# Types added from PSUM by VectorE, and sort marks made ahead of a wait, in a four-layer graph kernel

**Trace summary.** How to read it: one execution, slowest core, us unless ns; L and a number is a source line. 1 busy time by engine, 2 the same in 40 slices (tenths; PEclk the granted TensorE clock), 3 DMA queues, 4 the chain that set the end, 5 groups by cost and what they waited for, 6 DMA issues and landing times.

```text
span 5847.4 us, 72052 instructions
## 1 busy us (share of the span) xinstructions
PE 3476.4 (59%) x22522; PEld 2166.9 (37%) x22523; DVE 3979.3 (68%) x5453; ACT 1904.9 (33%) x2559; POOL 3886.9 (66%) x2523
## 2 busy tenths in 40 slices
PE   1322222222216567774336777889999977777777
PEld 1322222222202222223332222444444456666666
DVE  5799888898849989996998999162211054444444
ACT  1000000000014479994447998200111132222223
POOL 0488888888888889998888999403344055555553
PEclk6555555555557789996559999999999989898888
DMA  9522222222249933436993443767566633333343
GB/s 410 173 1 1 1 1 1 1 1 1 1 122 354 331 96 102 113 91 211 313 292 102 107 106 89 250 226 263 200 226 239 233 99 101 100 98 98 98 98 73
DMA packets 516365, 792.09 MB, mean 135 GB/s; under 512 B 293293, under 2 KB 428060, under 8 KB 478488
## 3 DMA queue, kind: packets, MB, share of 16 engines
q1 hardware_dynamic: 345974, 746.55, 39.4%
q0 software_dynamic: 164128, 41.46, 8.4%
q10 hardware_dynamic: 6146, 2.68, 0.2%
HBM read 605.93 MB, written 165.26 MB: 132 GB/s over the span
## 4 chain that ended last, share of the span: by engine, by line
PE 27%; DVE 22%; issue 17%; POOL 15%; DMA 8%; ACT 4%; SPq 1%; DVEq 0%; POOLq 0%; ACTq 0%
PE PS L753 16%; POOL edge_weight_and_count L682 15%; DVE tiles L1745 7%; PE PS L1113 5%; DVE feature_major L1685 5%; DMA tiles<-edge_weight_and_count 4%; DVE tiles L1738 3%; DMA copies_then_records<-edge_count 3%; PE PS L1129 3%; DVE feature_major L2062 2%; ACT feature_major L1457 2%; DVE tiles L2053 1%; PE PS L930 1%; DVE tiles L2051 1%; DVE tiles L2052 1%
## 5 line engine op out<-in xcount | busy, mean ns | idle before, releaser
L703 POOL DMA_INDIRECT sorted_edges<-record_slot,place_slot x784 | 1636.7, 2088 | 274.4 <-issue 228.0
L682 POOL DMA_INDIRECT edge_weight_and_count<-weight_and_count,target x784 | 1236.3, 1577 | 448.0 <-issue 244.7
L741 POOL DMA_INDIRECT feature_major<-message_table,copies_then_records x576 | 643.6, 1117 | 644.3 <-PE PS L1113 280.1
L753 PE MATMUL PS<-tiles,node_major 128*128 128x448 f32 (+1 forms) x2100 | 814.7, 546 | 10.5 <-ACT node_major L1218 10.5
L797 PE MATMUL PS<-consts,key_slot 128*128 128x128 f32 x798 | 197.1, 425 | 1027.5 <-DVE target L1560 1023.9
L753 PE MATMUL PS<-tiles 128*64 128x392 f32 (+1 forms) x3200 | 631.3, 516 | 282.0 <-DVE tiles L1745 280.5
L1745 DVE SCALAR_TENSOR_TENSOR tiles<-tiles,copies_then_records 128x1568 f32<-128x1568 f32 (+1 forms) x400 | 697.6, 1777 | 13.7 <-ACT tiles L1323 13.3
L1685 DVE SCALAR_TENSOR_TENSOR feature_major<-tiles,s,feature_major 128x1600 f32<-128x1600 f32 (+3 forms) x384 | 679.3, 1842 | 37.9 <-ACT tiles L1279 37.7
L1113 PE MATMUL PS<-tiles,feature_major 128*128 128x128 f32 x2880 | 474.4, 311 | 264.1 <-ACT feature_major L1457 263.9
L2048 DVE TENSOR_TENSOR tiles<-lane_row,edges 128x1280 f32<-128x1280 f32 x144 | 214.8, 1492 | 607.0 <-PE PS L1113 607.0
L722 POOL DMA_INDIRECT paired_edges<-copies_then_records,edges x232 | 228.8, 986 | 508.7 <-issue 324.6
(11 more groups left out here) (356 smaller groups left out, 4990.3 us busy)
## 6 DMA issues: line engine op xcount, KB each, us to landing
tiles<-edge_weight_turned SPq DMA_DIRECT2D x72, 1568.0 KB, 8.4
tiles<-edge_count SPq DMA_DIRECT2D x72, 1568.0 KB, 7.7
tiles<-edge_weight_and_count SPq DMA_DIRECT2D x48, 1600.0 KB
edge_weight_and_count<-feature_major SPq DMA_DIRECT2D x48, 1568.0 KB, 39.4
copies_then_records<-edge_count SPq DMA_DIRECT2D x192, 392.0 KB, 3.2
tiles<-edge_weight_and_count SPq DMA_DIRECT2D x48, 1536.0 KB
feature_major<-types_and_sources SPq DMA_DIRECT2D x144, 384.0 KB, 4.5
edge_weight_turned<-copies_then_records SPq DMA_DIRECT2D x48, 768.0 KB
```

The source lines that it names most:

```text
L682: nc.gpsimd.indirect_dma_start(out=edge_d, out_offset=bass.IndirectOffsetOnAxis(ap=idx[:, s, a:a + 1], axis=0), in_=pay[:, s, a, :], in_of ...
L703: nc.gpsimd.indirect_dma_start(out=rec_d, out_offset=bass.IndirectOffsetOnAxis(ap=place_slot[:, s, a:a + 1], axis=0), in_=rec_slot[:, s, a ...
L741: nc.gpsimd.indirect_dma_start(out=msg[i % GATHERED][:, a, :], out_offset=None, in_=table_d, in_offset=bass.IndirectOffsetOnAxis(ap=rec[:, ...
L753: return nc.tensor.matmul(out_ap, lhsT, rhs, start=start, stop=stop)
```

**Starting point.**

| what | value |
|---|---|
| time, median of 3 | 5847.49 us |
| the profiled execution's own time, and its span | 5849.5 us, 5847.4 us |
| busy share of the span: PE, DVE, ACT, POOL | 59%, 68%, 33%, 66% |
| message rounds, 5200 to 5400 us: busy PE, DVE, ACT, POOL | 151.17, 87.33, 54.56, 116.20 us |
| same stretch: mean granted TensorE clock | 0.89 |
| 4740 to 5750 us: one-hot instructions (line 2048), one a round | 132, so 1010 / 132 = 7.65 us a round |
| same stretch: TensorE's scatter (line 1113) waiting for ScalarE's Relu (line 1457) | 249.3 us in 133 waits |

**Reference program.**

```python
# second layer: three steps of
w = segment_sum(edge_vals[:, None] * v_prev[src], dst, n)
alpha = sum(w * v_prev, axis=0)
new_v = w - alpha * v_prev - beta * v_prev2
beta = sqrt(sum(new_v * new_v, axis=0)); v = new_v / beta
...
# fourth layer
et = edge_emb_W[edge_type]
m = relu(concatenate([x[src], et], -1) @ msg_W.T + msg_b)
agg = segment_sum(m, dst, n) / clip(deg, 1)[:, None]
out = agg @ upd_W.T + upd_b
# then a layer norm of x + out
```

**Modification.** ScalarE's copy of the type sums from PSUM to SBUF is taken out, and VectorE's addition reads the sums in PSUM. The first fill of a round now waits for that addition (`types_added`). VectorE issues the addition of round i ahead of the one-hots of round i+2. In the second layer, `column_tiles` and `mark_sources` are issued ahead of the wait for `group_turned` and of the scaling of `H`; the part that reads the counts is a function of its own after the scaling.

```diff
--- before.py
+++ after.py
@@ -372,7 +372,6 @@
         type_rows = [P3[0:TYPE_ROWS, s * GA * TP // 2:(s + 1) * GA * TP // 2].bitcast(BF16) for s in range(RING)]
         bent_ring = [P3[:, (RING * GA // 2 + s * GH) * TP:(RING * GA // 2 + (s + 1) * GH) * TP].rearrange("p (b n) -> p b n", n=TP)
                      for s in range(2 * RING)]
-        type_sums = [H[:, s * GA * TP:(s + 1) * GA * TP] for s in range(RING)]
         type_rest, type_id = den[0:TYPE_ROWS, 512:640], den[0:TYPE_ROWS, 704:705]
         type_stack = den[0:TYPE_ROWS, 640:704].bitcast(BF16)
         assert RING * ring_words <= 10176 and GATHERED * GA * TP <= NP and RING * (GA // 2 + 2 * GH) * TP <= NP and 3 * MC + (NT - in_p0) * (MC // 2) <= 3 * EC
@@ -1136,19 +1135,19 @@
                 at = offsets(i, 0)
                 pe.wait_ge(S("hots_made"), i + 1)
                 if not first:
-                    pe.wait_ge(S("blocks_bent"), i * 3)
+                    pe.wait_ge(S("blocks_bent"), i * 2)
                 for c in range(GA):
                     last = type_term(SM[:, c * TP:(c + 1) * TP], u, c, True)
                 last.then_inc(S("blocks_filled"), 1)
                 if not first:
                     scatter(bent_ring[2 * before + 1], before, GA + GH, at[0:3])
-                pe.wait_ge(S("blocks_bent"), i * 3 + 1)
+                pe.wait_ge(S("types_added"), i + 1)
                 fill(u, 0, at[3:6])
                 more = offsets(i, 1)
                 if not first:
                     pe.wait_ge(S("messages_made"), i * 1)
                     scatter(msg[g_before], before, 0, (at[6], at[7], more[0], more[1]))
-                pe.wait_ge(S("blocks_bent"), i * 3 + 2)
+                pe.wait_ge(S("blocks_bent"), i * 2 + 1)
                 fill(u, 1, more[2:5])
                 scatter(bent_ring[2 * u], u, GA, more[5:8]).then_inc(S("scattered"), 1)
 
@@ -1158,7 +1157,7 @@
                 for u in range(GATHERED):
                     message_round(i * GATHERED + u, u % RING, u, False)
             at, more = offsets(ROUNDS, 0), offsets(ROUNDS, 1)
-            pe.wait_ge(S("blocks_bent"), 3 * ROUNDS)
+            pe.wait_ge(S("blocks_bent"), 2 * ROUNDS)
             scatter(bent_ring[2 * RING - 1], RING - 1, GA + GH, at[0:3])
             pe.wait_ge(S("messages_made"), ROUNDS)
             scatter(msg[GATHERED - 1], RING - 1, 0, (at[6], at[7], more[0], more[1])).then_inc(S("scattered"), 1)
@@ -1441,11 +1440,6 @@
                 n, t = rows_of(tiles_of(b).stop - 1), tiles_of(b)
                 A_(NM[0:n, t.start:t.stop, :], bigT[0:n, t.start:t.stop, :], ACT.Copy).then_inc(S("msg_x_copied"), 1)
 
-            def copy_type_sums(i):
-
-                act.wait_ge(S("blocks_filled"), 3 * i + 1)
-                A_(type_sums[i % RING], SM[:, 0:GA * TP], ACT.Copy).then_inc(S("blocks_bent"), 1)
-
             def bend_block(i, half):
 
                 act.wait_ge(S("blocks_filled"), 3 * i + half + 2)
@@ -1457,7 +1451,6 @@
                 A_(msg[i % GATHERED], msg[i % GATHERED], ACT.Relu).then_inc(S("messages_made"), 1)
 
             for i in range(ROUNDS):
-                copy_type_sums(i)
                 if i:
                     bend_gathered(i - 1)
                 bend_block(i, 0)
@@ -1785,8 +1778,6 @@
             signal("norm2")
             dve.wait_ge(S("norm2_root"), 1)
             o(v.reciprocal(col("t2"), col("t1")))
-            dve.wait_ge(S("group_turned"), NG)
-            o(v.tensor_scalar(H, H, col("t2"), None, ALU.mult))
             for j in range(1, 4):
                 for name in ("Wself", "Wneigh"):
                     o(v.tensor_reduce(col("t0"), mat(f"{name}{j}"), AX.X, ALU.add))
@@ -1827,6 +1818,9 @@
                 o(v.scalar_tensor_tensor(rec[:, NA:NCH, 1], tile_row, float(TYPE_STEP * TYPES), rec[:, NA:NCH, 1], ALU.mult, ALU.add))
                 o(v.tensor_scalar(place2, tile_mask, float(TP), col("junk_id"), ALU.mult, ALU.add))
                 o(v.scalar_tensor_tensor(place2, code, 0.0, place2, ALU.is_equal, ALU.mult))
+
+            def read_counts():
+
                 dve.wait_ge(S("spare_results_made"), 1)
                 o(v.tensor_copy(column_count, SM[0:COPIES, 0:MC]))
                 signal("spare_results_read")
@@ -1879,10 +1873,12 @@
                 o(v.scalar_tensor_tensor(place2_i, place2_i, float(RW2), spare_i, ALU.mult, ALU.add))
                 signal("places_made")
 
+            column_tiles()
+            mark_sources()
+            dve.wait_ge(S("group_turned"), NG)
+            o(v.tensor_scalar(H, H, col("t2"), None, ALU.mult))
+            read_counts()
             for j in range(3):
-                if j == 0:
-                    column_tiles()
-                    mark_sources()
                 for b in range(CH):
                     bank_summed(dve, j, b)
                     o.add(v.tensor_tensor_reduce(chunk(P2, b), big[:, b, :], chunk(V[j], b), 1.0, 0.0, ALU.mult, ALU.add, alphas[:, b:b + 1]))
@@ -2056,17 +2052,17 @@
             def add_types(i):
 
                 u = i % RING
-                dve.wait_ge(S("blocks_bent"), 3 * i + 1)
+                dve.wait_ge(S("blocks_filled"), 3 * i + 1)
                 dve.wait_ge(S(f"gathered{i % GATHERED}"), 16 * GA * (i // GATHERED + 1))
                 rows_ = msg[i % GATHERED].rearrange("p b n -> p (b n)")
-                v.tensor_tensor(rows_, rows_, type_sums[u], ALU.add).then_inc(S("types_added"), 1)
+                v.tensor_tensor(rows_, rows_, SM[:, 0:GA * TP], ALU.add).then_inc(S("types_added"), 1)
 
             make_hots(0)
             make_hots(1)
             for i in range(ROUNDS):
+                add_types(i)
                 if i + 2 < ROUNDS:
                     make_hots(i + 2)
-                add_types(i)
             dve.wait_ge(S("table_out"), 16 * CH)
             o(v.memset(P0[:, N:NP], 0.0))
             dve.wait_ge(S("scattered"), ROUNDS + 1)
```

**Estimate beforehand.** The prediction took a loop across engines, with no engine full, to set the message rounds' pace. It summed 5847.5 + 58 (rounds) - 18.6 (marks) to about 5887 us, 8 times in 10 between 5838 and 5945.

**Effect.** Run time went up by 1.6%.

The changed kernel takes 5940.45 us, the median of 8 runs (5925.72 to 5950.87), against 5846.07 us before (5843.62 to 5849.15); the ratio is 1.0161, with a 95% interval of 1.015 to 1.0173. It is 94.4 us slower. The forecast was 5887 us.

What follows compares the result with a forecast made beforehand.

Steps and rivals of the forecast that it cites:

- The loop: Message rounds: Relu leaves the cross-engine loop, the 1.24 us first fill enters; +0.45 us a round, or +0.25 with overlap.
- The marks: Lanczos stage: marks made during VectorE's 115.8 us wait are ready in time, removing TensorE's wait: -18.6 us.
- the clock's share: Message rounds: TensorE's mean clock, already 0.89, may fall a little; included in +0.4 us a round, +58 us in all.
- The other side that was named: Message rounds: fill and scatter overlap, fewer half-clock stretches; rounds gain 0.1 us each, about 5815 us; faster 0.15.

**Why the prediction was right or wrong.**

The main cause of the slowdown is that VectorE's addition now holds the PSUM bank. The types lie in the bank that the first fill needs, so TensorE may not fill before the addition has read them; and the addition stands on VectorE behind one-hots that wait for the end of the round before. The fill has thereby moved from beside VectorE's work into the loop that sets the pace. The order was not at fault: with the addition ahead of the one-hots but ScalarE's copy kept, the kernel took 5603.35 us, against 5847.97 us before and 5940.45 us with the copy gone as well. ScalarE's copy looked like pure overhead, but it freed the bank without VectorE, and in the new order it lets the addition run a round ahead: with the copy kept, that kernel's rounds took 5.93 us, against 8.42 us without it and 7.63 us in the old kernel. The 144 message rounds lost 114 us in all (5940.45 us, against 5826.16 us with the early marks alone): the longer loop took 66 us of them at full clock, and TensorE's clock the other 48 us.

- **The loop was read rightly.** The loop: a round's last scatter frees the one-hots' buffer, VectorE makes new ones and adds the types, and then TensorE goes on. The forecast said that dropping the copy shortens nothing, that the Relu leaves the loop and that the first fill comes in, for 0.25 to 0.45 us a round at full clock. The fast rounds, which are the commonest, are 7.00 us before and 7.40 us after, and from the start of the one-hots to the scatter it is 4.55 us in place of 4.13 us. With TensorE's waits filled by matmuls of zeros, which holds the granted clock at 1.00, the changed kernel took 5804.87 us and the old one 5760.40 us. With the 21.8 us of the early marks that is 66 us, against the 58 us that the forecast gave for the rounds in all.
- **The marks were right.** A gain of 18.6 us was forecast, because VectorE had a wait of 115.8 us to make them in; the marks alone took the kernel from 5847.97 to 5826.16 us, 21.8 us.
- **The step that failed is the clock's share.** The forecast let TensorE's mean clock "fall a little" and took 0.4 us a round for loop and clock together. That sum was used up by the loop alone. The clock added as much again: over the last 136 of the 144 rounds the mean went from 7.63 to 8.42 us, 0.79 us, where the fast rounds went up by 0.40 us. Filling the waits showed the same: the slow stretches cost 135.6 us after and 87.6 us before, 48 us more. So the size came out as 94.4 us where 40 us was forecast.
- **What the small fall of the clock hid.** The granted clock over these 136 rounds went only from 0.89 to 0.86, but that is some 228 us at the lower of two levels before and some 321 us after. Against the fast rounds, the rounds lost 136 x 0.63 = 86 us before and 136 x 1.02 = 139 us after: about 0.4 us for each us at the lower level in both kernels. So most of the added loss is more time at the lower level, and not a higher price of that time. Why there is more of it stays open. TensorE's wait is longer (2.34 us for 1.93). Also more of TensorE's work is on the loop (at full clock 7.00 - 4.13 = 2.87 us before, 4.07 us after, which becomes 6.90 us in a slow round), so that a slow round lasts longer and has more time at the lower level for that alone. No run tells the two apart.
- **The other side that was named,** rounds 0.1 us shorter because the fill overlaps the scatter and the clock recovers, didn't happen. The overlap made little difference, and the clock recovered only when the wait was filled.

That the old order could not simply be kept with the copy gone follows from the code and was not tried: the addition of a round would stand behind one-hots that wait for that round's own scatter, which waits for the addition. Nor was the addition tried one place further ahead, before the one-hots that it now stands behind; nothing here shows whether the copy could be dropped then.

**What to carry to other kernels.**

Before a copy out of PSUM is removed, look at who waits for the bank: the copy may be the cheap thing that frees it, and whoever reads the bank in its place brings all that it waits for into the writer's loop. When a change moves TensorE's work from beside a wait onto the loop, price it at the clock that the stretch is really granted, and expect that share to move with the change: here the rounds at the lower clock doubled the cost read from those at full clock. Swap the order and drop the copy as two changes, each timed by itself: here one was worth 245 us and the two together, marks apart, lost 114 us.

**What the runs showed of the hardware.**

With waits of only 1.9 to 2.4 us in every round, of 7.0 or 7.4 us at full clock, TensorE was at the lower of its two levels, 1.2 GHz, part of the time: the granted clock was 0.89 and 0.86, and 1.00 (2.4 GHz) as soon as the same waits were filled. Matmuls of zeros that change no sum count as work for this: 6 or 8 of them a round made the kernel 87.6 and 135.6 us faster. The Trainium skill ("TensorE: Matmul & The Clock Gate", Part 1) says that the throttled state is the default and that activity releases it; the two filled runs agree with the second half of this, with 1.00 in both.

Reading the types from PSUM was no dearer than reading them from SBUF: the addition of 128x512 float32 took 0.67 us with one operand in PSUM and 0.73 us with both in SBUF. The Trainium skill ("VectorE: DVE Perf Modes", The perf-mode tier table) puts a float32 tensor_tensor in the same mode from either memory, and these two times agree.
